# Products of the unit matrix with itself in the pauses of TensorE behind the last feed-forward product

## The diff under test

`keep_running` takes the bank that it writes. In the tail of the kernel thirteen of its products are put into TensorE's stream: three behind the fourth `end_z`; two more once `xc_ready` says that the last rows are there; two before each of three waits on `h_ready` behind the eighth `end_z`; and two behind the first `hq_turn`. The waits on `xc_ready` and `h_ready` are new to TensorE at these places.

```diff
-            def keep_running(n):
+            def keep_running(n, bank=att_bank[1]):
                 for i in range(n):
-                    pe.matmul(att_bank[1][:, 0:P], ident[:, :], ident[:, :], start=True, stop=True)
+                    pe.matmul(bank[:, 0:P], ident[:, :], ident[:, :], start=True, stop=True)
...
             end_z(2)
             end_ffn2(b, 3)
             end_z(3)
+            keep_running(3, turn_bank)
+            pe.wait_ge(xc_ready, NQ)
+            keep_running(2, turn_bank)
             q_turn(b, 0, out_bank)
             end_z(4)
             end_z(5)
             q_turn(b, 1, out_bank)
             end_z(6)
             end_z(7)
+            for n in (2, 3, 4):
+                keep_running(2, turn_bank)
+                pe.wait_ge(h_ready, 4 * b + n)
...
             hq_turn(a, 0, late_h[0])
+            keep_running(2)
             end_last(0)
             hq_turn(a, 1, late_h[1])
             half_turn(0, 0)
```

## The program it belongs to

```python
x1 = _ln(x) * (1.0 + scale1) + shift1
q, k, v = split((x1 @ qkv_w + qkv_b).reshape(Bc, Tc, 3, H, DH))
attn = softmax(einsum('bthd,bshd->bhts', q, k) * scale)
x = x + gate1 * (einsum('bhts,bshd->bthd', attn, v) @ out_w + out_b)
x2 = _ln(x) * (1.0 + scale2) + shift2
x = x + gate2 * (gelu(x2 @ ffn_w1 + ffn_b1) @ ffn_w2 + ffn_b2)       # = xc
def _linear_bit(x, w, g):
    xq = _act_quant(_rmsnorm(x, g))      # rounded to -128..127 by the row's maximum
    wq = _ternary_quant(w)
    return einsum('bsd,od->bso', xq, wq)
h = silu(_linear_bit(xc, w1, g1)) * _linear_bit(xc, w2, g2)
out = x_in + _linear_bit(h, w3, g3)
```

## The kernel as it stood

| what | value |
|---|---|
| median of 3 runs | 358.45 us (356.87 to 358.72) |
| the profiled execution | 358.78 us, span of its records 356.9 us |
| TensorE (PE) busy | 333.7 us, 94% of the span |
| VectorE (DVE) busy | 222.5 us, 62% |
| ScalarE (ACT) busy | 175.9 us, 49% |
| GpSimd (POOL) busy | 130.1 us, 36% |
| mean granted clock of TensorE | 0.97 |

### Its profile

The page is one execution under the profiler, slowest core; times in us unless marked ns, Lnnn a source line. Parts: engine busy times, 40 slices in busy tenths (PEclk is TensorE's granted clock), DMA queues, the critical chain, the costliest instruction groups (busy, mean ns, idle before and its releaser), DMA issues. The chain is left out here.

```text
span 356.9 us, 9753 instructions
## 1 busy us (share of the span) xinstructions
PE 333.7 (94%) x4155; PEld 298.2 (84%) x4155; DVE 222.5 (62%) x442; ACT 175.9 (49%) x343; POOL 130.1 (36%) x113
## 2 busy tenths in 40 slices
PE   8899999999999999999999999999999998986645
PEld 7879899899998989989989997799987898974224
DVE  3688846825859852431565067596646897696675
ACT  1133545554424554447147173766354765174484
POOL 2686304100923861636022330227202122352650
PEclk9999999999999999999999999999999999999558
DMA  7985920400064540100010000100201001000001
GB/s 245 338 255 179 308 87 2 129 22 2 2 193 107 176 152 2 61 31 2 2 62 3 0 31 12 51 2 2 59 2 61 2 3 62 29 2 0 0 0 61
DMA packets 20834, 24.41 MB, mean 68 GB/s; under 512 B 1780, under 2 KB 18328, under 8 KB 20792
## 3 DMA queue, kind: packets, MB, share of 16 engines
q1 hardware_dynamic: 20416, 23.50, 21.2%
q10 hardware_dynamic: 376, 0.30, 0.3%
HBM read 22.68 MB, written 1.11 MB: 67 GB/s over the span
## 5 line engine op out<-in xcount | busy, mean ns | idle before, releaser
L1534 ACT ACTIVATE q_t<-proj_banks,bias_cols 128x256 f32<-128x256 f32 x64 | 30.6, 478 | 67.4 <-PE proj_banks L546 67.4
L546 PE MATMUL proj_banks<-x_hi,w_hi 128*128 128x256 f32 x256 | 53.6, 291 | 1.5 <-issue 0.8
L546 PE MATMUL proj_banks<-x_lo,w_hi 128*128 128x256 f32 x256 | 51.6, 283 | 0.4 <-DVE x_lo L1074 0.4
L546 PE MATMUL proj_banks<-x_hi,w_lo 128*128 128x256 f32 x256 | 51.5, 283 | 0.0
L546 PEld LDWEIGHTS proj_banks<-x_hi,w_hi 128*128 128x128 f32 x256 | 40.1, 191 | 2.7 <-issue 1.8
L546 PEld LDWEIGHTS proj_banks<-x_lo,w_hi 128*128 128x128 f32 x256 | 39.8, 191 | 0.6 <-DVE x_lo L1074 0.6
L1137 DVE TENSOR_TENSOR v_sb<-proj_banks,bv_row 128x512 f32<-128x512 f32 x32 | 21.6, 684 | 29.6 <-PE wide_banks L624 29.6
L546 PEld LDWEIGHTS proj_banks<-x_hi,w_lo 128*128 128x128 f32 x256 | 39.8, 191 | 0.0
L624 PEld LDWEIGHTS att_banks<-probs_t,v_sb 32*128 32x128 f32 x512 | 29.8, 186 | 5.5 <-issue 5.4
L624 PE MATMUL att_banks<-probs_t,v_sb 32*128 32x32 f32 x512 | 31.6, 272 | 0.0
L1534 ACT ACTIVATE k_t<-proj_banks,bias_cols 128x256 f32<-128x256 f32 x64 | 30.2, 471 | 0.0
(11 more groups left out here) (271 smaller groups left out, 784.3 us busy)
## 6 DMA issues: line engine op xcount, KB each, us to landing
stage<-in_L_cond_qkv_w SPq DMA_DIRECT2D x16, 256.0 KB, 4.0
gate<-gate_rows_scratch SPq DMA_DIRECT2D x48, 64.0 KB, 2.3
stage<-in_L_cond_qkv_w SPq DMA_DIRECT2D x4, 512.0 KB, 4.8
stage<-in_L_cond_out_w SPq DMA_DIRECT2D x4, 512.0 KB, 4.2
work<-in_L_ffn_w SPq DMA_DIRECT2D x2, 1024.0 KB, 9.7
xin<-in_x SPq DMA_DIRECT2D x7, 256.0 KB, 2.9
bv_row<-in_L_cond_qkv_b SPq DMA_DIRECT2D x4, 256.0 KB, 5.0
work<-in_L_cond_ada_w SPq DMA_DIRECT2D x1, 1024.0 KB, 9.7
```

Source lines behind the costliest of these rows:

```text
L546: mm = pe.matmul(dst, l, r, start=start and i == 0, stop=stop and i == len(seq) - 1)
L1534: act.activation(dst[:, h, :], proj_bank[h % 2][:, s * QT:(s + 1) * QT], ACT.Identity, bias=bias_cols[:, c:c + 1]).then_inc(qk_kept, 1)
```

## Measured

Run time stayed within half a per cent, down by 0.28%.

The kernel with the added products took 357.12 us (median of 20 runs, 355.43 to 358.20), the kernel before 358.19 us (20 runs beside it, 356.54 to 358.92). The ratio is 0.9972, with a 95% interval of 0.9959 to 0.9986: faster by 0.28%, about 1.1 us. The prediction said 355.7 us and faster by over 0.5%.

What follows compares the result with a forecast made beforehand. The prediction took the tail to be bound by short steps across engines with TensorE at half clock; 3.3 us from bank products plus about 0.2 us from transposes gave 355.0 us, weighed against 356.6 us to 355.7 us, range 354.4 to 358.2 us.

Steps and rivals of the forecast that it cites:

- The mechanism: Behind the last feed-forward product: short steps pass between engines, TensorE at half clock; the added products can only keep the clock.
- GpSimd's product on the late hidden rows: In the tail, 2.35 us from 333.36 us, behind VectorE and not TensorE: ends at 335.71 us whatever the clock.
- The price of the path: Four bank products between 330.8 and 340.4 us save 0.82 us each; last hidden tile ready some 3.3 us sooner.
- The rival: Posed with the experiments: the tail hangs on VectorE, ScalarE and GpSimd, a held clock worth little more; no chance given.
- Behind it little more: Behind the last hidden tile the chain is mostly ScalarE and VectorE, and shortens little more.
- the sum: Over the tail, clock held: 3.3 us from bank products, about 0.2 us from transposes; about 3.5 us, giving 355.0 us.
- the likeliest case: Tail from the first pause, ahead of the transposes at 329.42 us: added products hold the clock, for 355.0 us.
- fall once, between the second and the third bank product: Clock falls in a thin pause of about 2.8 us with four transposes; half of the gain goes: 356.6 us.
- The strongest way to the other side: First pause: five products fail to hold the clock, run twice as long, delay the transposes: 359.0 us; chance of slower 0.04.

## Review

### Why the prediction was wrong

The main cause: the thirteen products do not hold TensorE's clock. In the profiled execution with the change it fell twice in the tail (granted 0.50 in 330 to 332 us and in 338 to 340 us, full in 334 to 336 us and from 340 us on), and the four products with the first two ternary matrices in the last quarter (`end_z(4)` to `end_z(7)`, called bank products here) took 1.86, 1.62, 1.36 and 1.91 us, where such a product takes 1.04 us at full clock. With forty-five products, one group or more in every pause, the granted clock of the profiled execution was 1.00 to the end, each of the four took 1.02 to 1.03 us, and the kernel took 355.3 and 355.4 us in two runs, a ratio of 0.9935 (0.9915 to 0.9954) and 0.9924 (0.9900 to 0.9948) to before, against 0.9972 (0.9959 to 0.9986) with thirteen.

- **The mechanism was right.** The prediction took the tail to be bound by short steps behind one another with TensorE at half clock, and the clock to be what the added products could win. Filling the pauses moved the clock and the time together. It also had it right that GpSimd's product on the late hidden rows does not wait for TensorE: it began 8.31 to 8.32 us behind the start of the last bank product at full clock in the kernel before, with the change, with all pauses filled and with the bank products halved.
- **The price of the path was right, for an execution like the profiled one.** It was put at 3.3 us at the last hidden tile (the second product of VectorE into `h_odd`). With the four bank products cut to half of their work, and the clock as low as before, the tile came 3.41 us sooner and the kernel took 355.42 us. With all pauses filled it came 3.07 us sooner, although the added products then held the third bank product back by some 0.5 us (its input was ready at 334.65 us, it began at 335.29 us; 0.14 us is the usual step between the two). The rival, that VectorE, ScalarE and GpSimd hide most of it, is refuted by both.
- **"Behind it little more" was near.** From the last hidden tile to the last output the kernel before took 12.73 us and the one with the clock at full 12.32 us, 0.41 us less; the sum had left some 0.2 us for it. A product of the late hidden rows lay on the path before and went from 1.87 to 1.03 us; at full clock the chain passes beside it, through VectorE's maxima and ScalarE's rounding, so only half of these 0.84 us shows.
- **The step that failed: the likeliest case, in which the clock holds through the first pause.** The prediction let the clock hold, or fall once, between the second and the third bank product, for half of the gain. It fell behind that pause, and also ahead of the first bank product, in the pause to which the change gives five products: these end 1.93 us ahead of the transposes of the quantised rows (`q_turn`), and behind the transposes TensorE waits 0.78 us more. Of 3.3 us the profiled execution kept 0.99 us up to the last hidden tile: 0.20 us by the first transposes, 0.29 us by the second bank product, 0.50 us by the third, nothing by the first and the fourth. Another 0.40 us came behind it. Filling the empty pause in addition to the change gave 356.52 us, ratio 0.9955 (0.9938 to 0.9973), with the second bank product still at 1.90 us.
- **A second step failed: the gain was read from one execution.** The profile before has the clock at half for all of 330 to 348 us, and the sum took 3.5 us from it. With all pauses filled, the two ratios are worth some 2.3 and 2.7 us, so this term was about 1 us too large for the median. The executions of before differ: of 14 timed together, with mean granted clocks of 0.966 to 0.986, the nine at 0.976 or less took 358.25 to 358.97 us, the five above 356.36 to 357.55 us. A trace shows it too: with the five products in the first pause left out, TensorE's work up to the fourth bank product is that of the kernel before, and yet the profiled execution had the third and the fourth at 1.02 and 1.03 us, and the last hidden tile 2.30 us sooner than the profile of before. With the change, the five of 20 executions at 0.994 or 0.995 took 355.43 to 356.66 us, the other fifteen (0.976 to 0.990) 356.38 to 358.20 us. The change moves this spread; it does not end it. The mean clock is a rough sign of the tail alone: the profiled execution with the change also had 0.56 in 12 to 15 us, where the one before had 1.00, and reached the last bank product at full clock no later for it (324.77 against 325.05 us).
- **The strongest way to the other side did not come.** The products did not run at half clock in the first pause (five took 1.58 us together), and no step behind them began later for them.

Two things stay open. One is which of the two parts of the change brings the gain: the first five products alone had a ratio of 0.9994 (0.9974 to 1.0014), the last eight alone 1.0011 (0.9989 to 1.0032), both too near to before to be told from it. The other is what sets the point at which the clock falls in one execution and not in another.

### What to carry to other kernels

Work that is added only to hold a clock has to be judged pause by pause, and in several executions: a pause filled at its beginning and empty behind that still let the clock fall here, so put the filling behind semaphores that come up inside the pause. To price a clock before holding it, cut the matmuls on the path to half in the kernel as it is, for the time alone, as the sum is then incomplete: 355.42 us told what was to be had without any product added. That it came so close to the 355.3 us of the clock held is in part luck: the clock held won 0.41 us more behind the last hidden tile and lost some 0.5 us ahead of it to its own filling. And stop the filling short of the next real product, since ten products too near to it cost these 0.5 us.

### What the runs showed of the hardware

The granted clock falls at different points of the same work. The same empty pause of 3.34 us ahead of the first transposes was followed by a fall in 328 to 330 us in the kernel before (mean 0.68), and by one only in 330 to 332 us (mean 0.80) in the kernel with only the eight products behind the fourth bank product, which ran those transposes in 0.40 us instead of 0.61 us. The Trainium skill, page "TensorE: Matmul & The Clock Gate", section "What's actually happening", says that the monitor of TensorE's activity runs free and does not start anew with the kernel, so that the point of a change varies from run to run. These two traces agree that the point varies; what sets it they do not show.

The clock also fell behind shorter pauses than that one. With the change the longest pauses of TensorE in the tail were 1.93 and 2.22 us, and the clock fell behind both.
